# Perceiver kernel, wide cross-attention: turned probabilities fetched by unit (512 KB) instead of by pair of units (1 MB)

### Which function is being tuned?

```python
q = hidden_states @ Wq            # (8, 64, 1024): 16 heads of 64
k = encoder_hidden_states @ Wk    # context (8, 1024, 192)
v = encoder_hidden_states @ Wv
scores = jnp.einsum('bhsd,bhkd->bhsk', q, k) * scale
probs = jax.nn.softmax(scores, axis=-1)
out = jnp.einsum('bhsk,bhkd->bhsd', probs, v)
out = out.transpose(0, 2, 1, 3).reshape(B, S, H * Dh)
out = out @ Wo + bo
```

### What was edited?

Each unit is now fetched by a DMA of its own (512 KB), issued behind the four stores of that unit and waiting for these alone; the wait for the free buffer stands ahead of the first half. The semaphore that TensorE and the later stores wait on counts two fetches per pair. Bytes, row lengths in DRAM (4 KB) and buffers stay as they were.

```diff
         def turned_value(k, g):
 
-            return 16 * (16 * k + g // 2 + 1)
+            return 32 * (16 * k + g // 2 + 1)
...
-            def fetch_turned(k, g):
-
-                for j in range(2):
-                    sp.wait_ge(xa_stored[j], 64 * (32 * k + g + 1))
-                if g == 1:
-                    sp.wait_ge(xa_q, 8 * k + 8)
-                if g >= 4:
-                    sp.wait_ge(xa_Z, 2 * (32 * k + g - (3 if g < 30 else 2)) + 2)
-                sp.dma_start(turned_buffer(k, g), blocks_d[g % 2].rearrange("j to p q m -> (to p) j (q m)")) \
-                    .then_inc(xa_turned[g % 2], 16)
+            def fetch_turned(k, g, j):
+
+                sp.wait_ge(xa_stored[j], 64 * (32 * k + g + 1))
+                if j == 0:
+                    if g == 1:
+                        sp.wait_ge(xa_q, 8 * k + 8)
+                    if g >= 4:
+                        sp.wait_ge(xa_Z, 2 * (32 * k + g - (3 if g < 30 else 2)) + 2)
+                sp.dma_start(turned_buffer(k, g)[:, j, :].rearrange("p (q m) -> p q m", m=256),
+                             blocks_d[g % 2, j].rearrange("to p q m -> (to p) q m")).then_inc(xa_turned[g % 2], 16)
 
             def turn_weights(k, n):
 
                 sp.wait_ge(units_used, n - NSLOT + 1)
                 for t in range(64):
                     store_blocks(k, t)
-                    if t % 2 == 1:
-                        fetch_turned(k, t // 2)
+                    fetch_turned(k, t // 2, t % 2)
                     if t == 59:
                         sp.wait_ge(xa_Z, 2 * (32 * k + 27) + 2)
                         load(n)
```

### Where does the old version spend its time?

How to read it: one execution, slowest core, us unless ns; L and a number is a source line. 1 busy time by engine, 2 the same in 40 slices (tenths; PEclk the granted TensorE clock), 3 DMA queues, 4 the chain that set the end, 5 groups by cost and what they waited for, 6 DMA issues and landing times.

```text
span 1521.5 us, 22635 instructions
## 1 busy us (share of the span) xinstructions
PE 1373.7 (90%) x9164; PEld 895.2 (59%) x9164; DVE 935.9 (62%) x1717; ACT 601.3 (40%) x860; POOL 53.3 (4%) x67
## 2 busy tenths in 40 slices
PE   5988889899999999988888999999999888896987
PEld 2455558546566655766565466655656577783543
DVE  5547441379888888433443888888883367733434
ACT  4511111156666666212112666666651135431302
POOL 0000000100000000000001000000000002310000
PEclk9998699999999999999899999999999879997998
DMA  5310107247767767720021576776677216650000
GB/s 191 117 56 2 56 0 264 96 125 216 205 205 221 218 213 218 258 83 1 6 110 56 152 224 208 220 219 213 205 222 250 83 40 237 244 200 26 1 1 14
DMA packets 106071, 215.86 MB, mean 142 GB/s; under 512 B 10864, under 2 KB 76528, under 8 KB 98544
## 3 DMA queue, kind: packets, MB, share of 16 engines
q1 hardware_dynamic: 104816, 206.03, 41.6%
q0 software_dynamic: 1152, 8.39, 1.5%
HBM read 146.74 MB, written 67.63 MB: 141 GB/s over the span
## 4 chain that ended last, share of the span: by engine, by line
PE 64%; DVE 19%; DMA 7%; issue 4%; ACT 3%; POOL 2%; SPq 1%; POOLq 0%; DVEq 0%; ACTq 0%
PE ps L237 25%; PE ps L1702 3%; PE ps L1715 3%; PE ps L1703 3%; PE ps L1704 3%; PE ps L1682 3%; PE ps L1716 3%; PE ps L1683 3%; PE ps L1684 3%; PE ps L1685 3%; PE ps L1646 2%; PE ps L1688 2%; DMA ring<-blocks 2%; DMA blocks<-wk 2%; PE ps L1736 2%
## 5 line engine op out<-in xcount | busy, mean ns | idle before, releaser
L607 ACT ACTIVATE wk<-ps,wk 128x1024 f32<-128x1024 f32 x128 | 142.8, 1115 | 191.6 <-DVE wk L953 191.6
L953 DVE TENSOR_REDUCE wk<-ps 128x1 f32<-128x1024 f32 x128 | 155.7, 1216 | 87.2 <-PE ps L1688 87.2
L616 ACT ACTIVATE wk<-wk 128x1024 f16<-128x1024 f32 x128 | 184.9, 1445 | 53.7 <-DVE wk L960 53.2
L966 DVE SCALAR_TENSOR_TENSOR wk<-wk 128x1024 f16<-128x1024 f32 x128 | 179.3, 1401 | 0.0
L971 DVE STREAM_TRANSPOSE wk<-wk 128x1024 f32<-128x1024 f32 x128 | 156.9, 1226 | 0.1
L237 PE MATMUL ps<-wk,ring 128*128 128x128 f32 (+3 forms) x896 | 122.9, 296 | 7.8 <-PE ps L237 1.9
L237 PEld LDWEIGHTS ps<-wk,ring 128*128 128x128 f32 x896 | 108.5, 195 | 20.6 <-issue 13.3
L237 PE MATMUL ps<-ring,wk 128*128 128x256 f32 (+2 forms) x456 | 110.7, 397 | 4.8 <-DVE wk L1159 1.7
L237 PE MATMUL ps<-wk 16*64 16x64 f32 (+8 forms) x1188 | 91.3, 245 | 18.8 <-ACT wk L725 8.1
L1682 PE MATMUL ps<-ctx_T,ring 128*128 128x512 f16 x256 | 97.2, 380 | 3.6 <-DVE ring L949 3.0
L237 PEld LDWEIGHTS ps<-ring,wk 128*128 128x128 f32 (+2 forms) x456 | 84.5, 199 | 23.7 <-issue 6.7
(11 more groups left out here) (341 smaller groups left out, 2157.3 us busy)
## 6 DMA issues: line engine op xcount, KB each, us to landing
blocks<-wk SPq DMA_DIRECT2D x512, 128.0 KB, 3.5
ring<-blocks SPq DMA_DIRECT2D x40, 1024.0 KB, 5.4
ring<-units SPq DMA_DIRECT2D x34, 1024.0 KB, 5.8
xn_both<-blocks SPq DMA_DIRECT2D x22, 1024.0 KB, 5.6
ring<-experts SPq DMA_DIRECT2D x16, 1024.0 KB, 6.3
ring<-context SPq DMA_DIRECT2D x16, 384.0 KB, 3.8
wk<-context SPq DMA_DIRECT2D x16, 384.0 KB, 3.3
wk<-blocks SPq DMA_DIRECT2D x2, 1024.0 KB, 5.2
```

What stands on the lines that cost most here:

```text
L607: ACTE.activation(blocks, bank(2 * (t % 2), 2, 4, 128), ACT.Exp, bias=WNM[:, t % 4:t % 4 + 1], accum_out=WRS[:, t % 4:t % 4 + 1]).then_inc ...
L616: ACTE.activation(weight_halves(t)[0], WXP[:, t % 2, :], ACT.Identity, scale=WRI[:, t % 4:t % 4 + 1]).then_inc(xa_PH, 1)
L953: DVE.tensor_reduce(WNM[:, t % 4:t % 4 + 1], bank(2 * (t % 2), 1024), X, ALU.max, negate=True).then_inc(xa_max, 1)
L966: DVE.scalar_tensor_tensor(low, WXP[:, t % 2, :], WRI[:, t % 4:t % 4 + 1], high, ALU.mult, ALU.subtract).then_inc(xa_PL, 1)
```

### What were the times without the change?

| what | value |
|---|---|
| time, median of 3 runs | 1536.37 us (1526.82 to 1546.12) |
| profiled execution: its time / its span | 1523.36 us / 1521.5 us |
| TensorE busy over the span | 1373.7 us (90%), mean granted clock 0.951 |
| VectorE / ScalarE busy | 935.9 us (62%) / 601.3 us (40%) |
| TensorE busy in 450 to 500 us and in 980 to 1030 us | 50.00 and 49.95 of 50 us, granted clock 1.00 |
| VectorE / ScalarE busy in 450 to 500 us | 42.85 / 31.63 us |
| DMA share of 345 to 640 us (16 engines) | 70.7%, 220 GB/s mean |
| first store and last fetch of the first wide layer, issued at | 315.7 and 632.05 us |
| stores of blocks, x512, 128 KB each | median 3.5 us from issue to landing |
| fetches of blocks to the ring, x40, 1024 KB each | median 5.4 us |
| loads of the context to the ring, x16, 384 KB each | median 3.8 us |

### Did it help?

New time over old: 1.0533, so slower.

The changed kernel takes 1605.86 us (median of 4 runs, 1594.38 to 1613.75) against 1531.59 us for the kernel before beside it: a ratio of 1.0533, 95% interval 1.0464 to 1.0602. It is slower. Runs more than 1.5% above the fastest of their kernel, which have a lower granted clock, stand in the medians and ranges given here and not in the ratios. The profiled execution took 1594.38 us with a span of 1592.6 us, 71.1 us longer than before.

What follows compares the result with a forecast made beforehand. TensorE bounds the wide layers before, SyncE's queue after: 0.4 us x 64 units x 2 layers is 51 us, less 5 us for the ends, 46 us more than 1536, so about 1582 us, range 1526 to 1625.

Steps and rivals of the forecast that it cites:

- What bounds the kernel, and what the change adds: Wide layers: TensorE sets 5.0 us a unit; a second landing wait in SyncE's queue makes that queue the bound.
- The typical unit: SyncE's queue after the change: fetch, stores, wait, fetch needs about 5.4 us, the store landing at T + 5.4 to 5.8.
- The sum: Both wide layers: 0.4 us x 64 units x 2 layers is 51 us, less 5 us, so 46 us more.
- what a unit costs beyond TensorE's pace: Each unit in the wide layers: the queue's 5.4 us against TensorE's 5.0 us, 0.4 us a unit.
- TensorE's pace: Middle of a wide layer: 64 units take about 316 us, so 5.0 us a unit.
- What the smaller fetch gives back: TensorE's few us of fetch waits and part of the wait at each layer's start, perhaps 5 us over both layers.

### Why was the prediction right about the cause and too low about the size?

**What bounds the kernel, and what the change adds: right.** A unit is 128 rows of probabilities, stored to DRAM by four DMAs and fetched back, and two units are a pair. The prediction was that TensorE sets the pace of a wide layer at 5.0 us a unit, that fetch size is not what costs time there, and that the change puts a second wait for a landing into SyncE's in-order queue, which then becomes the bound. This second wait is the main cause of the measured 5.3% (ratio 1.0533). A run with the fetch left at 1 MB and only that wait added ahead of the odd unit's stores took 1616.2 us, 1.0534 of the kernel before. A run with both 512 KB fetches of a pair issued behind the odd stores, so without the wait, took 1517.94 us, 0.9904 of it. In the trace of the changed kernel the queue's wait for VectorE over 345 to 640 us fell from 88.1 us to 4.4 us while its wait for landing stores rose to 156.2 us: the slack that had hidden the landings was used up, and TensorE's waits for the fetches rose from 3.5 to 28.5 us.

The Trainium skill, "DMA: Bandwidth & Descriptors", section "Anatomy of one DMA — SWDGE (gpsimd) path", says of DMA engines in general that a semaphore wait happens on the issuing sequencer before dispatch, and that the DMA engines just consume their queues. The 156.2 us of waits on SyncE's own queue agree. Nothing in the data made the odd stores depend on the even landing; the order in the program did.

**The typical unit: near, and in part by luck.** The prediction said 5.4 us a unit: the landing of the even stores 7.2 us after a 1 MB fetch, less 1.3 to 1.6 us that half a fetch saves. The median interval between two fetches is 5.32 us. But 7.2 less 1.3 to 1.6 is 5.6 to 5.9 us, and not the 5.4 to 5.8 us that the prediction wrote and took the low end of. Nor did the saving come as reckoned: half the fetch took 1.05 us off the landing of the even stores (from first issue to last landing a median of 5.94 us before and 4.89 us after), and 0.7 us more came from their being issued 0.44 us behind the fetch instead of 1.15 us.

**The sum: too low, 46 us where the span grew by 71.1 us.** The term that was too small is what a unit costs beyond TensorE's pace: 0.4 us in the prediction, 0.60 us measured (a mean of 5.53 us after, against a mean pair of 9.86 us, 4.93 us a unit, before). Over the 124 units from the first pair to the last in both layers 0.60 us is the 74 us that the two layers lost. The step that failed is pricing every unit at the typical cycle: 19 of the 126 intervals were 5.9 us or longer, most of them 6 to 7 us, two of 8.6 and 10.0 us where a block of weights is loaded in between, and they lift the mean 0.21 us above the median, which is 26 us of the loss. TensorE's pace, 5.0 us where 316 us over 64 units is 4.94, was 0.07 us too high; the typical cycle, 5.4 for 5.32, was 0.08 us too high and cancels it. Before, single stores landed late too, up to 7.8 us from issue, but the mean pair, 9.86 us, was no longer than the median one, 9.93 us: the queue's spare time took them up. With no spare time left each late landing adds to the time.

**What the smaller fetch gives back: 5 us, of the right size.** With both 512 KB fetches behind the odd stores the two layers took 302.7 + 303.4 us from the fetch that completes the first pair to the last fetch, 5.4 us less than the 307.0 + 304.5 us before; that is one trace of each. In the changed kernel TensorE's first product of turned probabilities in the first wide layer started at 328.6 us instead of 330.5 us. What lies outside the two stretches, 3.0 us shorter in sum, does not measure this gain, as the part between the layers alone took 7.8 us longer, at a mean granted clock of 0.90 instead of 0.93. The Trainium skill, "DMA: Bandwidth & Descriptors", section "Rules for kernel authors", advises 1 MiB or more per DMA for bandwidth. Here, where TensorE and not bandwidth set the pace, 1 MB brought the kernel nothing over two fetches of 512 KB behind the same stores (0.9904).

**What stays open.** Behind an early even fetch the odd stores land later: from first issue to last landing they took 4.84 us in the median with the change and 3.84 us before, while the even stores, behind half the fetch, gained the 1.05 us above. Worked out from these medians, the two shifts about cancel over a pair, which leaves the second wait as the net loss; no run has one of them alone. With the fetches moved to GpSimd's queue the stores waited for VectorE alone and the two layers lost 28.4 us instead of 74.1 us. How much of that is the early fetch and how much the later landing of GpSimd's fetches, up to 11.0 us after issue, is not shown. Why single landings come late was not tried.

### What carries over to other kernels?

Count the waits for a landing in one in-order queue, not its bytes: if the queue waits for its producer anyway, one such wait can be free, as before the change, and the second can make the queue the bound. Before splitting a transfer, read from the profile how much the queue still waits for the producer, and put the new wait behind the issues that don't need it. Once a queue has no slack, price it by the mean of its cycle with the late landings in it, and not by the typical one.

### What did the runs show of the hardware?

TensorE's clock fell inside a wide layer of the changed kernel, where before it was at 1.00 throughout 875 to 1160 us. The windows of the second layer (us, busy time of each engine, granted clock, DMA share, GB/s):

```profile
1140.00:1150.00 10.00, 9.69 (x68) 5.94 (x67) 7.31 (x11) 5.18 (x7) 0.00 (x0) 1.00 0.55 174
1150.00:1160.00 10.00, 7.11 (x43) 3.87 (x41) 9.43 (x12) 5.57 (x8) 0.00 (x0) 0.87 0.67 210
1160.00:1170.00 10.00, 10.00 (x61) 5.88 (x60) 3.89 (x5) 3.79 (x5) 0.00 (x0) 0.79 0.69 210
1170.00:1180.00 10.00, 10.00 (x68) 5.97 (x66) 7.78 (x12) 5.02 (x8) 0.00 (x0) 1.00 0.59 179
```

The first matmul after the fall, on TensorE's timeline:

```profile
1158.30 0.40 PE L1701 MATMUL ps<-ring,ctx_keys 128*128 128x256 f16 x1 [2.89 <-DMA ring<-blocks]
```

TensorE had worked at 1.00 up to 1155.4 us and then waited 2.89 us for a fetch; the matmuls behind the wait took 0.41 us where they take 0.27 at the full clock, and the full clock was back at 1164.3 us, after 6 us of matmuls without a gap. From 1159 to 1163 us the granted clock was 0.50, the lower of its two levels (1.2 of 2.4 GHz). So a wait for a fetch can be followed by some us of slower matmuls. That this cost the kernel time is not shown: the stores in that time were issued at 1159.99 and 1165.20 us, 0.4 us behind their fetches as elsewhere, so SyncE's queue was not held up. Nor does the clock have to explain why the second layer lost 40.3 us and the first 33.8, as 2.5 us of this difference lie in the kernel before, whose second layer was the shorter one.
